# One macaron layer on one core: units of attention batch by batch, queries and keys in slots, value products in column strips

### Which function is being tuned?

```python
def ffn(x):                                   # three 256x256 products, then tanh
    return jnp.tanh(x @ W1 @ W2 @ W3 + bias)

def attn(x):                                  # B 8, S 1024, H 16, dh 16
    xn = layernorm(x) * ln_g + ln_b
    q, k, v = (heads_of(xn @ W + b) for W, b in ((Wq, bq), (Wk, bk), (Wv, bv)))
    p = (sinusoidal_pe(S, 256) @ Wp).reshape(S, H, dh)          # the same for every batch
    content = einsum('bihd,bjhd->bhij', q + u_bias, k)
    pos = relative_shift(einsum('bihd,jhd->bhij', q + v_bias, p))
    a = softmax((content + pos) * dh ** -0.5, axis=-1)
    return einsum('bhij,bjhd->bihd', a, v).reshape(B, S, D) @ Wo + bo

x = x + 0.5 * ffn(layernorm(x))
x = x + attn(layernorm(x))
x = x + 0.5 * ffn(layernorm(x))
```

### Which lines change?

Units go batch by batch (`b h` in place of `h b`). A slot of `queries` in DRAM holds 64 rows: twice the content queries of unit u and twice the positional queries of unit u+1, so that one transfer fills one side of `left`. For that the front stores both forms of the queries twice, and it deals the columns of Wq, Wk and Wp into two halves of each head. `keys` has a unit's two halves of the keys in 32 rows. All positional keys stay in SBUF (`pos_keys`); GpSimd copies a unit's part into `right`. The value products give each of the four query tiles its own column strip and add over all eight key tiles there, so that a single transpose replaces the fold. The turn and the exponentials come one tile later in the order, the value products, their copy and the normalisation as the diff has them.

```diff
 # front, SyncE: what is stored for each group
-                    for o, copied in ((2, k_copied), (0, q_copied), (1, q_copied)):
-                        sp.wait_ge(copied, g)
-                        dst = a["qk_rows"][o, b, :, k * ROWS:(k + 1) * ROWS]
-                        sp.dma_start(dst.rearrange("(c p) s -> p c s", p=P), qk[k][:, o, :, :])\
+                    sp.wait_ge(k_copied, g)
+                    for c in range(C):
+                        sp.dma_start(a["keys"][b * H:(b + 1) * H, k, c * half:(c + 1) * half, :], qk[k][:, 2, c, :])\
                             .then_inc(qk_out[k], 16)
+                    sp.wait_ge(q_copied, g)
+                    for o, slot in ((0, b * H + 1), (1, b * H)):
+                        for c in range(C):
+                            for strip in (2 * o, 2 * o + 1):
+                                sp.dma_start(a["queries"][slot:slot + H, strip, c * half:(c + 1) * half,
+                                                          k * ROWS:(k + 1) * ROWS], qk[k][:, o, c, :])\
+                                    .then_inc(qk_out[k], 16)
 ...
 # attention, SyncE
-            def load_qv(u):
-                if u.past(BODY):
-                    at_once(sp, pos_mm, u.units(TILES, -TILES))
-                h, _ = u.head_batch()
-                for n, first in enumerate((2 * STRIP, 3 * STRIP)):
-                    sp.dma_start(left[u.side][first:first + STRIP:2, :], rows_of("q_v", u)).then_inc(qv_in[u.side], 16)
-                    sp.dma_start(right[u.side][first:first + STRIP:2, :],
-                                 a["pos_rows"][bass.ds(h * DH, DH), n * HALF:(n + 1) * HALF])\
-                        .then_inc(qv_in[u.side], 16)
-
-            def load_qk(u):
+            def load_queries(u):
                 if u.past(BODY):
                     at_once(sp, con_mm, u.units(TILES, -TILES))
+                at_once(sp, pos_mm, u.units(TILES))
+                rows = 2 * STRIP if u.last_unit() else P
+                sp.dma_start(left[u.side][0:rows:2, :],
+                             a["queries"][u.unit() + 1].rearrange("s d m -> (s d) m")[0:rows // 2, :])\
+                    .then_inc(q_in[u.side], 16)
+
+            def load_keys(u):
+                if u.past(BODY):
+                    at_once(sp, con_mm, u.units(TILES, -TILES))
+                sp.dma_start(right[u.side][0:2 * STRIP:2, :], a["keys"][u.unit()].rearrange("n d m -> (n d) m"))\
+                    .then_inc(k_in[u.side], 16)
+
+            def load_values(u):
+                if u.past(BODY):
                     at_once(sp, v_ready, u.units(1, -1))
-                for n, first in enumerate((0, STRIP)):
-                    sp.dma_start(left[u.side][first:first + STRIP:2, :], rows_of("q_u", u)).then_inc(qk_in[u.side], 16)
-                    sp.dma_start(right[u.side][first:first + STRIP:2, :], rows_of("k", u)[:, n * HALF:(n + 1) * HALF])\
-                        .then_inc(qk_in[u.side], 16)
-                h, b = u.head_batch()
-                sp.dma_start(v_in[u.side][:, :], a["values"][h * B + b, :, :]).then_inc(vals_in[u.side], 16)
+                sp.dma_start(v_in[u.side][:, :], a["values"][u.unit(), :, :]).then_inc(vals_in[u.side], 16)
 ...
 # attention, TensorE
-                for g in range(4):
-                    kt = 4 * half + g
-                    ins = pe.matmul(ps_pv[VW * g:VW * (g + 1), :], v_aug[t.side][:, kt, :],
-                                    prob[t.t // QUAD % 2][:, kt, :], start=(half == 0), stop=(half == 1))
+                for kt in range(TILES // 2 * half, TILES // 2 * (half + 1)):
+                    for g in range(QUAD):
+                        ins = pe.matmul(ps_pv[VW * g:VW * (g + 1), :], v_aug[t.side][:, kt, :],
+                                        prob[t.t // QUAD % 2][:, kt, g * P:(g + 1) * P],
+                                        start=(kt == 0), stop=(kt == TILES - 1))
 ...
-                for k in range(QUAD):
-                    ins = pe.matmul(ps_head[:, k, 0:VW], head_T[:, k * P:(k + 1) * P], keep["fold"][:, :],
-                                    start=True, stop=True)
-                ins.then_inc(head_mm, 1)
+                pe.transpose(ps_head[:, :, :].rearrange("p g v -> p (g v)"), head_T[:, :], keep["ident"][:, :])\
+                    .then_inc(head_mm, 1)
 ...
-                if t % QUAD == 1 and Tile(r, t - 5).real():
-                    times_values(Tile(r, t - 5), 0)
                 if t % QUAD == 2 and Tile(r, t - 6).real():
-                    times_values(Tile(r, t - 6), 1)
-                if t % QUAD == 0 and Tile(r, t - 8).real():
-                    fold(Tile(r, t - 8))
-                if Tile(r, t - 1).real():
-                    turn(Tile(r, t - 1))
+                    times_values(Tile(r, t - 6), 0)
+                if t % QUAD == 3 and Tile(r, t - 7).real():
+                    times_values(Tile(r, t - 7), 1)
+                if t % QUAD == 1 and Tile(r, t - 9).real():
+                    turn_heads(Tile(r, t - 9))
+                if Tile(r, t - 2).real():
+                    turn(Tile(r, t - 2))
 ...
 # attention, GpSimd: every eighth tile
+                pool.tensor_copy(right[1 - u.side][P // 2:P, :],
+                                 keep["pos_keys"][P // 2:P, bass.ds(u.unit() % H * HALF, HALF)]).then_inc(p_ready, 1)
```

More of the change, by code:

```diff
@@ L38 @@
 X_RING = 5
-BIAS_LOADS = 14
+BIAS_LOADS, VECTOR_LOADS = 4, 14
+QK_STORES = 5 * C
 def at_once(eng, sem, value):
@@ L107, in sems @@
             return [sem(f"{name}{k}") for k in range(n)]
-        w_ffn, aux1, aux2, w_pos = (sb(n, [P, C, D]) for n in ("w_ffn", "aux1", "aux2", "w_pos"))
+        w_ffn, aux1, aux2 = (sb(n, [P, C, D]) for n in ("w_ffn", "aux1", "aux2"))
+        wq_rows, wk_rows, wp_rows, w_pos = (sb(n, [P, C, D]) for n in ("wq_rows", "wk_rows", "wp_rows", "w_pos"))
         pe_T = sb("pe_T", [P, C, S])
@@ L118, in front_phase @@
         zeros = sb("zeros", [P, 2 * TILES])
-        ffn_in, bias_in, pos_w_in, score_zero, pos_out = (
-            sem(n) for n in ("ffn_in", "bias_in", "pos_w_in", "score_zero", "pos_out"))
-        (w_turned, w_copied, aux_mm, aux_copied, w3_mm, w3_copied, zeroed, halved, ln_b_spread, bias_mm, bq_k_ready,
+        ffn_in, bias_in, vectors_in, pos_w_in, score_zero, pos_out, pos_keys_in = (
+            sem(n) for n in ("ffn_in", "bias_in", "vectors_in", "pos_w_in", "score_zero", "pos_out", "pos_keys_in"))
+        (qk_dealt, pos_dealt, pos_blank, w_turned, w_copied, aux_mm, aux_copied, w3_mm, w3_copied, zeroed, halved, ln_b_spread, bias_mm, bq_k_ready,
          qkv_scaled, pos_mm, pos_copied) = (
-            sem(n) for n in ("w_turned", "w_copied", "aux_mm", "aux_copied", "w3_mm", "w3_copied", "zeroed", "halved",
+            sem(n) for n in ("qk_dealt", "pos_dealt", "pos_blank", "w_turned", "w_copied", "aux_mm", "aux_copied", "w3_mm", "w3_copied", "zeroed", "halved",
                              "ln_b_spread", "bias_mm", "bq_k_ready", "qkv_scaled", "pos_mm", "pos_copied"))
@@ L158, in by_feature, with dealt @@
             return v.rearrange("(c p) -> p c", p=P)
+        def dealt(w):
+            return w.rearrange("p (h c d) -> p c h d", c=C, d=DH // C)
         steps = range(-4, GROUPS + 1)
@@ L182, in _ @@
                     sp.wait_ge(pos_copied, 1)
-                    sp.dma_start(a["pos_rows"].rearrange("(c p) m -> p c m", p=P), pos[:, :, :]).then_inc(pos_out, 16)
+                    for c in range(C):
+                        sp.dma_start(a["pos_rows"][:, c * DH // C:(c + 1) * DH // C, :], pos[:, c, :])\
+                            .then_inc(pos_out, 16)
+                if g == 3:
+                    sp.wait_ge(pos_out, 16 * C)
+                    sp.wait_ge(pos_blank, 1)
+                    for n in range(2):
+                        first = (2 + n) * STRIP
+                        sp.dma_start(keep["pos_keys"][first:first + STRIP:2, :].rearrange("d (h m) -> d h m", h=H),
+                                     a["pos_rows"].rearrange("h d m -> d h m")[:, :, n * HALF:(n + 1) * HALF])\
+                            .then_inc(pos_keys_in, 16)
                 if real(g - 1) and g % 2 == 0:
@@ L249, in positions @@
             def positions():
-                pe.wait_ge(pos_w_in, 32)
+                pe.wait_ge(pos_dealt, 1)
                 pe.wait_ge(w3_copied, 1)
@@ L316, in _ @@
             with nc.allow_non_contiguous_dma(reason="vectors of 256 by feature"):
-                for k, v in ((LN_B, a["L0_attn_ln_b"]), (LN_G, a["L0_attn_ln_g"]), (BQ, a["L0_attn_bq"]),
-                             (BK, a["L0_attn_bk"]), (U, a["L0_attn_u_bias"].rearrange("h d -> (h d)")),
-                             (V, a["L0_attn_v_bias"].rearrange("h d -> (h d)"))):
[L320 to L325, removed]
+                act.dma_start(cols[:, LN_B, :], by_feature(a["L0_attn_ln_b"])).then_inc(bias_in, 16)
+                for w, src in ((keep["wv"], "L0_attn_Wv"), (wq_rows, "L0_attn_Wq"), (wk_rows, "L0_attn_Wk")):
```

(107 more changed lines are left out.)

34 lines of the change are left out of this document (16 added, 18 removed).

### What did one profiled run look like?

How to read it: one execution, slowest core, us unless ns; L and a number is a source line. 1 busy time by engine, 2 the same in 40 slices (tenths; PEclk the granted TensorE clock), 3 DMA queues, 4 the chain that set the end, 5 groups by cost and what they waited for, 6 DMA issues and landing times. The chain is left out here.

```text
span 3568.8 us, 85700 instructions
## 1 busy us (share of the span) xinstructions
PE 3338.3 (94%) x24380; PEld 1826.7 (51%) x24380; DVE 1811.5 (51%) x3599; ACT 2310.6 (65%) x3253; POOL 1241.6 (35%) x1212
## 2 busy tenths in 40 slices
PE   7996999999999999999999999999999999999988
PEld 5673444444444444444444444444444444444467
DVE  6871444444444444444444444444444444444457
ACT  2443676676776667666666667776767676776633
POOL 1111333333333333333333333333333333333310
PEclk9997999999999999999999999999999999999989
DMA  4655999999999999999999999999999999999962
GB/s 147 204 186 196 372 377 371 376 373 373 374 377 374 376 374 374 372 375 372 375 373 371 372 370 376 372 375 375 377 374 371 377 372 372 377 376 375 339 184 100
DMA packets 439308, 1221.81 MB, mean 342 GB/s; under 512 B 59360, under 2 KB 143840, under 8 KB 439264
## 3 DMA queue, kind: packets, MB, share of 16 engines
q1 hardware_dynamic: 435824, 1219.72, 94.2%
q10 hardware_dynamic: 3440, 1.53, 0.2%
HBM read 624.38 MB, written 596.65 MB: 342 GB/s over the span
## 5 line engine op out<-in xcount | busy, mean ns | idle before, releaser
L776 DVE CUSTOM_DVE_ANT_0 at_pos_in<-at_ps_con,at_pos_in 128x1024 f32<-128x1024 f32 x1024 | 1254.1, 1225 | 1583.4 <-PE at_ps_con L664 1353.8
L813 POOL TENSOR_SCALAR at_pos_in<-at_pos_in,at_neg_max 128x1024 f32<-128x1024 f32 x1024 | 1145.5, 1119 | 1906.9 <-DVE at_neg_max L776 1906.9
L744 ACT ACTIVATE at_pos_out<-at_ps_pos 128x1024 f32<-128x1024 f32 x1024 | 1048.9, 1024 | 602.5 <-PE at_ps_pos L664 602.5
L753 ACT ACTIVATE at_prob<-at_ps_turn 128x512 f32<-128x512 f32 x2048 | 1110.7, 596 | 362.6 <-PE at_ps_turn L687 362.6
L664 PE MATMUL at_ps_con<-at_right,at_left 32*128 32x512 f32 x4096 | 1156.2, 640 | 149.3 <-DVE at_neg_max L776 147.3
L687 PEld LDWEIGHTS at_ps_turn<-keep_ident,at_pos_in 128*128 128x128 f32 x8192 | 898.7, 143 | 628.7 <-issue 426.8
L664 PE MATMUL at_ps_pos<-at_right,at_left 32*128 32x512 f32 x4096 | 1163.7, 644 | 25.8 <-DMA at_right<-scratch_pos_rows 17.9
L687 PE MATMUL at_ps_turn<-keep_ident,at_pos_in 128*128 128x128 f32 x8192 | 1113.7, 279 | 2.3
L699 PE MATMUL at_ps_pv<-at_prob,at_v_aug 128*32 128x512 f32 x4096 | 545.3, 605 | 0.8 <-issue 0.8
L664 PEld LDWEIGHTS at_ps_con<-at_right,at_left 32*128 32x128 f32 x4096 | 308.2, 183 | 341.2 <-ACT at_pos_out L744 196.7
L710 PEld LDWEIGHTS at_ps_head<-keep_fold,at_head_T 128*128 128x128 f32 x2048 | 247.8, 191 | 195.7 <-DVE at_head_T L784 148.6
(11 more groups left out here) (85 smaller groups left out, 1227.6 us busy)
## 6 DMA issues: line engine op xcount, KB each, us to landing
scratch_scores<-at_pos_out SPq DMA_DIRECT2D x1024, 512.0 KB, 7.7
at_pos_in<-scratch_scores SPq DMA_DIRECT2D x1024, 512.0 KB, 7.8
at_left<-scratch_qk_rows SPq DMA_DIRECT2D x512, 64.0 KB, 5.2
scratch_qk_rows<-fr_qk SPq DMA_DIRECT2D x48, 512.0 KB, 5.8
fr_x<-in_L_attn_x_dram SPq DMA_DIRECT2D x16, 512.0 KB, 6.1
scratch_x<-fr_x_bo SPq DMA_DIRECT2D x16, 512.0 KB, 3.2
scratch_values<-fr_values SPq DMA_DIRECT2D x8, 1024.0 KB, 5.2
at_right<-scratch_pos_rows SPq DMA_DIRECT2D x256, 32.0 KB, 5.9
```

The source lines that it names most:

```text
L744: act.activation(pos_out[:, t.slot, :], ps_pos[:, :, :].rearrange("p a m -> p (a m)"), ACT.Copy)\
L753: act.activation(prob[t.t // QUAD % 2][:, 4 * n:4 * n + 4, k * P:(k + 1) * P], ps_turn[:, n, :].rearrange("p (j i) -> p j i", i=P), ACT.Exp)\
L776: dve.tensor_tensor_reduce(pos_in[:, t.slot, :], ps_con[:, :, :].rearrange("p a m -> p (a m)"), pos_in[:, t.slot, :], -SCALE, 3.0e38, ALU. ...
L813: pool.tensor_scalar(pos_in[:, t.slot, :], pos_in[:, t.slot, :], -1.0, neg_max[:, t.slot:t.slot + 1], ALU.mult, ALU.add).then_inc(shifted, 1)
```

### How long did it take before?

| | before |
|---|---|
| median of 3 runs | 3577.3 us |
| profiled execution, time | 3570.63 us |
| profiled execution, span | 3568.8 us |
| PE busy (share of the span) | 3338.3 us (94%) |
| ScalarE busy | 2310.6 us (65%) |
| VectorE busy | 1811.5 us (51%) |
| GpSimd busy | 1241.6 us (35%) |
| bytes moved | 1221.81 MB, mean 342 GB/s |
| granted TensorE clock, mean | 0.989 |

### What was expected?

PE sets attention's pace before, the transfers after: about 65 us expected from attention (25 at 374 GB/s, 85 at about 382), the front about balanced, giving 3512 us in a range of 3400 to 3600.

### Did it help?

New time over old: 0.9776, so faster.

The kernel after takes 3496.55 us (median; 3496.32 to 3496.67), the kernel before 3577.14 us in the same comparison: a ratio of 0.9776, 95% interval 0.9761 to 0.979, or 80.6 us less.

What follows compares the result with a forecast made beforehand.

Steps and rivals of the forecast that it cites:

- Attention was said to give about 65 us: In attention, between 25 us over 1024 tiles at 374 GB/s and 85 us at about 382 GB/s.
- TensorE saves 0.95 us in four tiles: In attention, one transpose replaces the fold's eight instructions of 135 ns: 0.95 us less per four tiles, 0.24 per tile.
- Taking the value products as unchanged: In attention, value products keep their columns in four times as many, quarter-length instructions; their 358.0 us taken as unchanged.
- off the path as was said: In attention, VectorE's 686 ns copy shrinks to a quarter, but is not on the path.
- TensorE alone would then allow a pace of 2.6 us: In attention, after the fold's saving, PE alone would allow about 2.6 us per tile, against 2.981 before.
- The transfers take over, at about 382 GB/s: In attention, transfers then set the pace: 2.957 us per tile at 374 GB/s, 2.90 if they reach about 382.
- The loads are worth 0.7% of bytes: In attention, a unit's traffic falls from 8704 to 8640 KB, 0.7%.
- The front comes out about balanced: In front, 16.8 MB more stored costs 0 to 10 us, about balanced by the shorter wait for the first weights.
- The slower way: In attention, short value products do not overlap across strips, 64 ns each instead of 33: 3840 us; slower's chance 0.16.

Runs made afterwards that it cites:

- the kernel with products alone: The kernel before with only attention's compute changed: value products in four column strips, one transpose for the fold, later places in the order; 3631.04 us, ratio 1.0147.

### Why was the prediction near, and where its reasons missed?

The forecast was 3512 us in a range of 3400 to 3600; 3496.55 was measured. Attention was said to give about 65 us and gave 65.9 between the two traces. That close an agreement is in part luck, as it covers missed reasons.

**The main cause** is a pair. With the new loads in both, the value products with a column strip for each query tile and the single transpose take the time from 3561.36 us (with the old products and the fold) to 3496.55; by the ratios to before, 0.9947 and 0.9776, that is 61 us of the 80.6. All the rest of the change alone brings the other 19. With the old loads the same products and transpose cost time: 3631.04 us, 1.47% over before, and 3621.74 us (1.31%) without the later places in the order. The loads make the products' gain possible.

**TensorE saves 0.95 us in four tiles.** Too large by a quarter: the fold fell from 1.08 to 0.33 us, 0.75 less, where the forecast left only 0.13 for the transpose. Taking the value products as unchanged held (2.13 and 2.16 us for four tiles). VectorE's copy fell from 686 to 287 ns and not to a quarter, off the path as was said.

**TensorE alone would then allow a pace of 2.6 us.** This step failed. It spread the saving over four tiles, but content scores have a single pair of banks, so no tile was shorter than products plus VectorE's pass, 2.67 us, and tiles with value products take 3.10. In the trace after, where every tile's scores had landed at least 1.5 us before their use, the engines' pace is the whole 2.915 us. Only 0.29 us in four tiles counted, by shortening the fold's tile from 2.99 us to 2.70 on average.

**The transfers take over, at about 382 GB/s.** Right in size (379 measured) and half right as a mechanism. The trace after has no wait for a transfer; but with VectorE's pass a fifth shorter it took the same 3496.26 us and waited 965.8 us in 2000 for scores, and with 5.9% more bytes it took 3631.91. So the limit of the transfers lies close to the engines' 2.915 us: a tile's share of a unit (8640 KB) takes 2.93 us at the 377 GB/s of the shorter pass and 2.88 at the 384 with more bytes. The Trainium skill, page "HBM Reference", section "Specifications (TRN2)", puts the share of one core at about 358 GB/s and says that a core streaming alone measures well above it; this case's 373, 379 and 384 GB/s, held over 1000 us, agree.

**The loads are worth 0.7% of bytes.** This failed by the widest margin. The old nine loads of a unit are issued at two places of a queue that has to keep order and waits for under a tenth of the time (172.3 us in 2000; 603.9 with the new loads). Issues there follow each other at some 0.75 us, so scores are held back and then come in a bunch: the write of a unit's third tile went out 3.4 us after its scores were ready in before, 4.8 with the new products beside the old loads, and 0.1 in the kernel after. Splitting the new loads into nine at the old places, at unchanged bytes, cost about 39 us by the ratios (3529.13 us); loads wholly as before cost about 104 us (3594.51). The Trainium skill, page "DMA: Bandwidth & Descriptors", section "Rules for kernel authors", says to merge many small transfers into one and that under 64 KB one pays mostly overhead. The cost of nine pieces of 16 to 64 KB agrees with the advice; no run parts a piece's own overhead from its place in the queue. The same page of the Trainium skill, section "Issuing engines are not separate DMA queues", calls the time to issue usually small beside the transfer itself. One issue is so here, some 0.55 us against 6.5 to landing, but 26 of them in a unit left the in-order queue little time to wait.

**The front comes out about balanced.** It gained 6.8 us. VectorE's wait for the first weights fell from 12.1 us to 6.2 and TensorE's wait behind it from 11.8 to 1.3, and the 16.8 MB more went through at 286 GB/s in place of 212.

**The slower way** had TensorE's short products take 64 ns each. They took 34 (370.6 us / 10972). The way that did lead to slower in the runs was not among the rivals: the new products beside the old loads.

Open: the kernel with products alone stays 0.8 points (some 28 us) above the one with all loads as before. The front explains 7 us; unit order, layout of the scratch tensors, and the later reuse of buffers were not tried apart. It is also open why the new products with the old loads are slower than before, and not merely without gain: they are four times as many instructions, and the scores that come late hit the last tiles of a unit (3.46 us in place of 3.11 for the seventh), but no run parts the two. Nor is it settled why splitting and the positional keys' 64 KB cost far more together than their bytes.

### What carries over to other kernels?

Work out the pace tile by tile, not as a mean: a saving counts only down to the next loop that the tile has to run through. When engines are made faster beside an in-order queue of transfers, look at how that queue is filled (its waits, bunches of small issues) before counting the gain. A trace without waits for transfers does not show that they have room; shortening an engine or adding bytes does.

### What did the runs show of the hardware?

- A share of 1.02 of the transfer engines went with 367, 371, 374 and 379 GB/s in different kernels, with and without waits for transfers: the share did not tell whether there was room. Time to landing told it only at the ends: 6.4 to 6.5 us for the scores' writes in the three kernels with no such wait, 9.5 and 10.0 with the shorter pass of VectorE and with more bytes. Between them 7.5 us went with 198.5 us of waits in one kernel and 375.3 in another, 7.7 with 94.0.
- Value products of 128 columns in four strips cost nearly as much as those of 512 columns: 2.16 and 2.13 us for four tiles, 64 and 16 instructions.
- With the old loads, products and a transpose that keep TensorE less busy (1758.2 us in 2000 in place of 1901.7), in more instructions, made the kernel 1.3 to 1.5% slower.
- On the in-order queue of SyncE an issue took 0.66 and 0.57 us on average for the 512 KB of scores, written and read, and 0.61 and 0.54 for loads of 32 KB: it didn't follow the size.
